# Maxima ring and exponential ring at attention's tail, expert bias, and the front of the delta rule

## The chip, the core and the metric

The program runs on one core of a Trainium2 chip. A core has five engines with instruction streams of their own: PE (TensorE, matrix products), DVE (VectorE), ACT (ScalarE), POOL (GpSimd) and SP (SyncE, here the issuer of nearly all DMAs). They meet only through semaphores. The metric is the device time of one execution in microseconds (us); lower is better.

## The reference, cut to what matters

The input x has 2 sequences of 1024 tokens with 128 channels. Four blocks are added to it in turn, each on a layernorm of x:

```
x = x + attention(layernorm(x))      # 16 heads of 8 channels, causal softmax, then Wo
x = x + experts(layernorm(x))        # 16 experts: each token goes to the one of highest score, at most 128 tokens each
x = x + delta_rule(layernorm(x))     # W_in, causal-like convolution of 4 taps, silu, projections, gated delta rule, norm, W_out
x = x + channel_mix(layernorm(x))    # shifted mixing, sigmoid gate, squared relu

# an expert:      y = relu(buf @ W1[e] + b1[e]) @ W2[e] + b2[e]
# the delta rule: S = S * exp(g_t);  u = beta_t * (v_t - k_t S);  S = S + k_t u;  o_t = q_t S
#                 x-half and z-half of layernorm(x) @ W_in are convolved; q, k, v, g, gates are projections of the x-half
```

## The kernel before, in words

All tensors stay in SBUF; PSUM has eight banks of 128 x 512 fp32. Each engine's instructions are written out by hand in one order, block after block (`a_` attention, `b_` experts, `c_` delta rule, `d_` channel mix), and waits on counting semaphores tie the streams together.

**Attention.** There are 16 groups, each one sequence half and four heads. A group has 4 or 8 key tiles; the list TILES holds all 96 tiles in order. For each group PE first makes score pieces (products L610, causal mask L616) and DVE takes their row maxima (L852, line of the reduction). POOL splits the maxima in three bf16 parts (`max_parts`, L502 to L505), PE turns them (`turn_max`, L625), ACT copies them (L765), and SP writes them as extra rows into the queries (`max_rows`, L448). Then PE makes score tiles that already have the maximum subtracted (`prob_pair`, L641, two banks at a time), ACT takes the exponential (`exp_piece`, L758), POOL zeroes the upper triangle on diagonal tiles (`mask_probs`, L510), and PE multiplies with the values (`times_v`, L660). A plan (LEAD) says how many pieces have been issued ahead of each tile; tile TAIL, number 81, is the one by which all maxima are issued. What DVE reads from PSUM goes through a ring of two bank pairs (VRING, `vpair`, banks 0 to 3), what ACT reads through a ring of three banks (SRING, `sbank`, banks 4 to 6). A step of the DVE ring waits until the step before the last has been read; a pair of the ACT ring waits until only one exponential is unread.

From tile 82 on the ring of DVE carries other work: the turned sums of a group (`turn_sums`, then `normalise` on DVE, L863), and for three of the four chunks of tokens the experts' routing: layernorm statistics (`ln_stats`) on DVE, the power -0.5 on POOL (`ln_power`, L252), the scaled rows on DVE (`ln_apply`, L260), then on PE `route` (L1044 and L1050) and `count_tokens`. When DVE has the places (`give_places`), POOL sends each block of 128 tokens to its expert's place in DRAM with an indirect DMA (`to_place`, L1017). POOL's stream is in this order: the three powers at tile 81, the split of the last group's maxima at tile 82, the masks at the diagonal tiles, and from tile 91 on two sends after each tile. The last chunk is routed after attention's end. SP's stream puts at group 8 the constants of the experts (`expert_constants`, L306 to L317): two fills of 1 MB, the gate's weights, the biases b2 (8 KB, into one partition) and the first four experts' weights. Its next step is `max_rows` of group 9.

**Experts.** For each expert PE turns its 128 rows (L1102), makes the hidden layer (L1086), and the answer (L1111) with one more product that adds b2 (L1112). DVE and ACT each do half of bias and relu (L1220, L1128), ACT copies the answer out (L1143), POOL scatters it (L1030). Weights are in four slots; SP loads the next when a slot's answer is done.

**Delta rule, front.** For each quarter (512 tokens) DVE adds the answers to x (L1227) and makes the statistics, POOL the power; then DVE scales all four quarters (L260), PE turns them (L267), ACT copies (L272), PE makes x-half and z-half with W_in (L1412, one bank each), ACT copies the eight results (L1608). DVE convolves the x-half of each sequence (L1723, L1725), ACT takes silu of it (L1611), PE projects chunks of 32 tokens in 11 groups (`project_chunks`, L1450, two banks), ACT copies each group (L1650). Every sequence is handled in two halves (hf); the second projections come after `gate_conv` (L1479, the z-half's convolution on PE). From the gram products (L1467) DVE solves a triangular system by 31 steps of substitution (L1802, L1804), turns it (L1812, `c_tt`), PE multiplies (`solve_products`, L1499), ACT copies (L1677), and so on through the states. Three times PE runs `keep_clock` (L1598): 112, 80 and 48 products of bf16 128 x 128 whose result nobody reads. The second and third start when DVE's substitution is four steps from its end (`c_fs`).

The three orders that the steps below follow:

```
POOL: if k == TAIL: ln_power x3 | max_parts at the tile before its group's turn | mask_probs | if k >= TAIL + 10: to_place x2
PE:   4 x ln_transpose, 8 x W_in, keep_clock(112), project_chunks(0), gate_sums, gram_products, gate_conv, project_chunks(1), keep_clock(80), solve_products(0)
ACT:  4 x ln_copy, 8 x copy of W_in's results, 2 x silu, copy_projections(0), decay_logs
```

## Time and profile before

| | |
|---|---|
| time before, median of 3 runs | 650.81 us (649.4 to 651.12) |
| the profiled execution's own time | 647.09 us |
| its span, first to last instruction | 645.3 us |
| busy PE / DVE / ACT / POOL | 470.8 / 413.8 / 298.6 / 142.7 us |
| mean granted clock of TensorE | 0.824 of full speed |

The span runs through four stages: attention to about 328 us, experts to 386, delta rule to 613, channel mix to the end. Busy shares are means over stages with different limits, so the steps below are read from the stage in which each edit lies: which wait ends last there. The granted clock has two levels, 1.00 (2.4 GHz) and 0.50 (1.2 GHz); a value between them is a stretch that holds both.

### The profile page before, as it was taken

To read this page: it belongs to the slowest core of one execution; us is meant where nothing else is said; L and a number is where in the kernel's file an instruction comes from. 1 tells how busy PE (TensorE), PEld (TensorE's weight loads), DVE (VectorE), ACT (ScalarE), POOL (GpSimd) and SP (SyncE) were. 2 spreads that over 40 slices of the span, in tenths; PEclk is the share of its full clock that TensorE was granted. 3 is DMA by queue.
4 is the path that set the end of the run, shared out by engine and by line. 5 is a ranking of instruction groups with operands and counts; after the bars stand their busy time and mean duration, and the time that the engine had idled before them with its cause. 6 is when DMAs were issued, how large, how long until landed. Compare 5 with 4: busy or idle time off the path is not lost.

```text
span 645.3 us, 18155 instructions
## 1 busy us (share of the span) xinstructions
PE 470.8 (73%) x7816; PEld 278.8 (43%) x7816; DVE 413.8 (64%) x799; ACT 298.6 (46%) x692; POOL 142.7 (22%) x249
## 2 busy tenths in 40 slices
PE   4778888886998999687419953948965778666455
PEld 2433343332333332132309842635555668465243
DVE  6785677784888988631222218659995998401597
ACT  2624576673787877556004421553314422223133
POOL 4013233212111122215322325106100800000020
PEclk9856999897999999888558985978978757885679
DMA  3688203095110000000025840000000000000002
GB/s 93 170 191 194 40 4 99 3 206 171 16 25 4 5 12 3 2 2 30 26 82 158 237 127 13 1 3 3 2 2 3 4 5 4 3 4 5 0 2 65
DMA packets 46695, 32.52 MB, mean 50 GB/s; under 512 B 9495, under 2 KB 44055, under 8 KB 46615
## 3 DMA queue, kind: packets, MB, share of 16 engines
q1 hardware_dynamic: 45592, 29.14, 18.6%
q0 software_dynamic: 1024, 2.23, 1.0%
q8 instruction: 62, 1.02, 0.7%
q14 instruction: 17, 0.14, 0.1%
HBM read 19.16 MB, written 11.80 MB: 48 GB/s over the span
## 4 chain that ended last, share of the span: by engine, by line
PE 44%; DVE 23%; ACT 9%; issue 7%; SPq 7%; DMA 7%; POOL 3%; DVEq 0%; ACTq 0%; POOLq 0%
PE ps L660 8%; PE ps L641 5%; DVE mx L852 5%; ACT PR L758 4%; PE ps L610 3%; DMA QS<-MT 3%; PE ps L1598 3%; PE ps L1086 3%; PE ps L1111 2%; DVE mt L1802 2%; PE ps L1544 2%; DMA Dk<-KP 2%; DVE bst L239 2%; PE ps L1568 2%; PE ps L1580 2%
## 5 line engine op out<-in xcount | busy, mean ns | idle before, releaser
L852 DVE TENSOR_REDUCE mx<-ps 128x2 f32<-128x1024 f32 (+3 forms) x160 | 172.2, 1114 | 51.4 <-PE ps L616 33.1
L758 ACT ACTIVATE PR<-ps 128x512 f32<-128x512 f32 (+3 forms) x384 | 167.4, 489 | 74.3 <-PE ps L641 71.3
L660 PE MATMUL ps<-PR,VX 128*9 128x256 f32 (+4 forms) x1408 | 102.4, 366 | 8.6 <-POOL PR L510 4.5
L641 PE MATMUL ps<-QS,KS 51*128 51x512 bf16 (+3 forms) x384 | 69.0, 356 | 20.3 <-DMA QS<-MT 9.2
L610 PE MATMUL ps<-KS,QS 48*128 48x512 bf16 (+3 forms) x384 | 66.9, 356 | 12.9 <-DVE mx L852 7.4
L510 POOL TENSOR_SCALAR_AFFINE_SELECT PR<-PR 128x512 f32<-128x512 f32 x64 | 40.8, 638 | 103.9 <-ACT PR L758 103.9
L641 PEld LDWEIGHTS ps<-QS,KS 51*128 51x128 bf16 x384 | 18.9, 94 | 87.7 <-ACT PR L758 62.7
L660 PEld LDWEIGHTS ps<-PR,VX 128*9 128x9 f32 x1408 | 21.5, 89 | 47.2 <-issue 19.4
L267 PE MATMUL ps<-ident,XN 128*128 128x128 f32 x48 | 12.4, 416 | 33.0 <-DVE XN L260 32.9
L1220 DVE TENSOR_SCALAR hs<-ps,b1T 128x128 f32<-128x128 f32 x32 | 9.7, 346 | 39.5 <-PE ps L1086 39.5
L616 PE MATMUL ps<-maskW,eyeW 64*128 64x128 bf16 (+1 forms) x512 | 34.0, 224 | 0.0
L616 PEld LDWEIGHTS ps<-maskW,eyeW 64*128 64x128 bf16 x512 | 26.9, 106 | 14.2 <-issue 4.3
L610 PEld LDWEIGHTS ps<-KS,QS 48*128 48x128 bf16 x384 | 20.0, 99 | 21.5 <-DVE mx L852 15.8
L1568 PE MATMUL ps<-Sx,AG 32*32 32x48 f32 x512 | 23.2, 262 | 7.6 <-issue 7.6
L1802 DVE TENSOR_TENSOR mt<-scr,Mp 128x31 f32<-128x31 f32 (+15 forms) x62 | 27.1, 438 | 2.1
L1683 ACT ACTIVATE Sx<-ps 128x48 f32<-128x48 f32 x64 | 13.1, 211 | 32.9 <-PE ps L1544 30.6
L1565 PE MATMUL ps<-Wd,KA 32*32 32x48 f32 x512 | 22.6, 262 | 4.7 <-issue 4.0
L1544 PE MATMUL ps<-Sx,AG 32*32 32x48 f32 x512 | 21.6, 252 | 5.0 <-ACT Sx L1683 2.7
L502 POOL CAST m<-mx 128x16 bf16<-128x16 f32 x16 | 3.2, 201 | 97.8 <-DVE mx L855 67.9
L267 PEld LDWEIGHTS ps<-ident,XN 128*128 128x128 f32 x48 | 8.5, 212 | 37.8 <-DVE XN L260 28.0
L252 POOL TENSOR_TENSOR rstd<-ve,neghalf 128x4 f32<-128x4 f32 x16 | 16.5, 1033 | 32.7 <-DVE ve L244 32.7
L1568 PEld LDWEIGHTS ps<-Sx,AG 32*32 32x32 f32 x512 | 19.4, 151 | 8.7 <-issue 8.6
(270 smaller groups left out, 891.4 us busy)
## 6 DMA issues: line engine op xcount, KB each, us to landing
W1s<-in_L_ffn_W_dram SPq DMA_DIRECT2D x16, 256.0 KB, 3.2
W2s<-in_L_ffn_W_dram SPq DMA_DIRECT2D x16, 256.0 KB, 4.0
QS<-Dq SPq DMA_DIRECT2D x6, 384.0 KB, 5.9
KS<-Dk SPq DMA_DIRECT2D x6, 384.0 KB, 9.5
Dq<-QP SPq DMA_DIRECT2D x4, 384.0 KB, 5.8
Dk<-KP SPq DMA_DIRECT2D x4, 384.0 KB, 6.3
BT<-places SPq DMA_DIRECT2D x4, 288.0 KB, 3.9
X<-in_L_attn_x_dram SPq DMA_DIRECT2D x4, 256.0 KB, 4.1
```

Source lines behind the costliest of these rows:

```text
L267: i = nc.tensor.transpose(bank(b)[:, j * P:(j + 1) * P], XN[:, 4 * q + j, 0:D], ident[:, :])
L510: nc.gpsimd.affine_select(out=o, in_=o, compare_op=ALU.is_ge, fill=0.0, base=0, pattern=[[0, HG], [1, P]], channel_multiplier=-1).then_inc ...
L610: mm = nc.tensor.matmul(o[:, j, z * w:z * w + w], QS[rows, 2 * b + c, g, a, qi * P:qi * P + P], KS[rows, 2 * b + k0 // QH, g, a, 0:w], sta ...
L616: mm = nc.tensor.matmul(o[:, j, z * w + w - P + 64 * h:z * w + w], eyeW[rows, at:at + P], maskW[rows, at + 64 * h:at + P], start=False, st ...
L641: nc.tensor.matmul(sbank(r + j)[:, 0:w], KS[rows, 2 * b + kb // QB, g, a, kb % QB * P:(kb % QB + 1) * P], QS[rows, 2 * b + c, g, a, QH - w ...
L660: mm = nc.tensor.matmul(bank(PVB)[32 * e:32 * e + HD + 1, 512 - w + lo:512 - w + lo + n_q], VX[:, b * BPB + kb, 4 * g + e, :], PR[:, tile_ ...
L758: nc.scalar.activation(PR[:, k % SLOTS, e, 0:w], sbank(r)[:, 0:w], ACT.Exp).then_inc(a_sr, 1)
L852: nc.vector.tensor_reduce(o, x, AX.X, ALU.max, negate=True).then_inc(a_vr, 1)
L1544: mm = nc.tensor.matmul(state_bank(k, b)[band(h), 0:DV], AG[band(h), hf, n, 0:32], Sx[band(h), b, k, :], start=False, stop=True)
L1565: nc.tensor.matmul(o[band(h), c % 8 * DV:(c % 8 + 1) * DV], KA2[band(h), hf, n, 32:64], Wd[band(h), hf, n, 0:DV], start=True, stop=False)
L1568: mm = nc.tensor.matmul(o[band(h), c % 8 * DV:(c % 8 + 1) * DV], AG[band(h), hf, n, 32:64], Sx[band(h), b, k, :], start=False, stop=True)
L1802: v.fence(nc.vector.tensor_tensor(m, Lp[:, r0, r0 + 1:CH].unsqueeze(2).to_broadcast([P, r, w]), Mp[:, r0, 0:w].unsqueeze(1).to_broadcast([ ...
```

## The change

- Attention's tail: from tile 82 on DVE's ring has one bank pair (0 and 1) and ACT's ring five banks (2 to 6). In DVE's ring a step then waits until the step right before it has been read (`vec_need`). A pair of ACT's ring is issued when three exponentials are still unread (`sca_need`); the first two steps in the new banks wait for all maxima.
- POOL: the three powers come at tile 82, behind the split of the last group's maxima; one send, not two, follows each of the last tiles; the last chunk's power stands four sends before the end of the first twelve.
- Experts: b2 is loaded to all 128 partitions (1 MB instead of 8 KB); the product that added it is gone; DVE adds it when it takes the answer out, ACT no longer copies the answer.
- Layernorm before the delta rule: DVE makes only a shift (minus mean times power) for each quarter, ACT scales the rows (Identity with scale and bias), quarter by quarter as they come.
- Front of the delta rule: quarter by quarter, two banks for the turned rows, two for the x-half, four for the z-half; the z-half's copies come later; convolution and silu go by half sequences; the second halves' silu stands between the first projections' copies and `decay_logs`. The pads of the convolution are set earlier by POOL. All three `keep_clock` and `c_fs` are gone.

Left out below are declarations, the same exchange of a wait in five more functions (`r - 1` or `r - 2` for `vec_need(r)` or `free_banks`), and the move of `gate` to another stack.

```diff
     for k, (n, i) in enumerate(TILES):
+        if k == TAIL + 1:
+            v0, s0 = len(vec), len(sca)
         sca += [("rows", m) for m in rows_due(k)]
...
+def vec_need(r):
+    return r if r >= VTAIL else r - 1
+def sca_need(r):
+    return r - 2 if r < STAIL else r - 4 if r >= STAIL + 2 else 0
...
-            sp.dma_start(b2r[:, :, :], t["L0_ffn_b2"].rearrange("(a e) d -> a e d", a=1)).then_inc(b_cw, 16)
+            sp.dma_start(b2t[:, :, :], t["L0_ffn_b2"].rearrange("(a e) d -> a e d", a=1).to_broadcast([P, E, D])).then_inc(b_cw, 16)
...
         def vpair(r):
-            return ps[:, 2 * (r % 2):2 * (r % 2) + 2, :]
+            return ps[:, 0:2, :] if r >= VTAIL else ps[:, 2 * (r % 2):2 * (r % 2) + 2, :]
         def sbank(r):
-            return bank(4 + r % 3)
+            if r < STAIL:
+                return bank(4 + r % 3)
+            at = (r - STAIL) % 5
+            return bank(2 + at if at < 2 else 4 + (STAIL + at - 2) % 3)
...
-                if k == TAIL:
+                if k == TAIL + 1:
                     for z in range(CHUNKS - 1):
                         ln_power(pool, 1, z, ORDER[z])
                 if key_tiles(GROUPS[n][1])[i][1] == key_tiles(GROUPS[n][1])[i][0] * P:
                     mask_probs(pool, n, i)
                 if k >= TAIL + 10:
-                    for j in range(sent, sent + 2):
-                        to_place(pool, j)
-                    sent += 2
+                    to_place(pool, sent)
+                    sent += 1
             for j in range(sent, EARLY):
+                if j == EARLY - 4:
+                    ln_power(pool, 1, CHUNKS - 1, ORDER[CHUNKS - 1])
                 to_place(pool, j)
...
-                pe.wait_ge(a_vr, r - 1)
+                pe.wait_ge(a_vr, vec_need(r))
...
+        def free_banks(pe, r0, r1):
+            if r0 < STAIL + 2 and r1 >= STAIL:
+                pe.wait_ge(a_vr, VTAIL)
+            if max(sca_need(r0), sca_need(r1)):
+                pe.wait_ge(a_sr, max(sca_need(r0), sca_need(r1)))
...
-                pe.wait_ge(a_sr, r - 1)
+                free_banks(pe, r, r + 1)
...
         def b_pool(pool, c):
-            ln_power(pool, 1, CHUNKS - 1, ORDER[CHUNKS - 1])
             for j in range(EARLY, NB):
                 to_place(pool, j)
...
             for q in range(4):
                 ln_power(pool, 2, q, q)
+                if q == 0:
+                    pool.wait_ge(b_x, 4)
+                    for x in (XC, ZC):
+                        nc.gpsimd.memset(x[:, :, 0:1], 0.0).then_inc(c_pad, 1)
+                        nc.gpsimd.memset(x[:, :, S + 1:S + 3], 0.0).then_inc(c_pad, 1)
...
-                nc.tensor.matmul(o, hs[:, e % 2, f, :], W2s[:, e % WSLOT, f, :], start=f == 0, stop=False)
-            nc.tensor.matmul(o, ones[0:1, :], b2r[:, e, :], start=False, stop=True).then_inc(b_y, 1)
+                mm = nc.tensor.matmul(o, hs[:, e % 2, f, :], W2s[:, e % WSLOT, f, :], start=f == 0, stop=f == FC - 1)
+            mm.then_inc(b_y, 1)
...
-                if e >= 1:
-                    answer_copy(act, e - 1)
-            answer_copy(act, E - 1)
...
-        def answer_copy(act, e):
-            act.wait_ge(b_y, e + 1)
-            nc.scalar.activation(YS[:, e, :], bank(4 + e % 2)[:, 0:D], ACT.Copy).then_inc(b_ys, 1)
+        def answer_out(dve, e):
+            dve.wait_ge(b_y, e + 1)
+            nc.vector.tensor_tensor(YS[:, e, :], bank(4 + e % 2)[:, 0:D], b2t[:, e, :], ALU.add).then_inc(b_ys, 1)
...
+                if e >= 1:
+                    answer_out(dve, e - 1)
+            answer_out(dve, E - 1)
...
                 ln_stats(v, q)
-                if q == 3:
-                    ln_apply(dve, 2, 0, 0)
-            for q in (1, 2, 3):
-                ln_apply(dve, 2, q, q)
+                if q:
+                    ln_shift(dve, q - 1)
+            ln_shift(dve, 3)
...
+        def ln_shift(dve, q):
+            dve.wait_ge(ln_rstd, 8 + q + 1)
+            j = slice(4 * q, 4 * q + 4)
+            nc.vector.scalar_tensor_tensor(shift[:, j], mv[:, j, 0], -1.0, rstd[:, j], ALU.mult, ALU.mult
+                                           ).then_inc(ln_sh, 1)
+        def ln_scale(act, q):
+            act.wait_ge(ln_sh, q + 1)
+            for j in range(4 * q, 4 * q + 4):
+                i = nc.scalar.activation(XN[:, j, 0:D], X[:, j, :], ACT.Identity, bias=shift[:, j:j + 1],
+                                         scale=rstd[:, j:j + 1])
+            i.then_inc(ln_xn, 1)
...
-            pool.wait_ge(c_xce, 8)
+            pool.wait_ge(c_xz, 4)
...
         def c_pe(pe):
-            for q in range(4):
-                ln_transpose(pe, 2, q, (0, 1, 2, 3)[q])
             pe.wait_ge(c_ld, C_LD)
             pe.wait_ge(b_ys, E)
+            ln_transpose(pe, 2, 0, 0)
             for q in range(4):
+                if q < 3:
+                    if q:
+                        pe.wait_ge(ln_xt, 4 + q)
+                    ln_transpose(pe, 2, q + 1, (q + 1) % 2)
                 pe.wait_ge(ln_xt, 4 + q + 1)
-                for w in range(2):
-                    n = 2 * q + w
-                    if n >= 4:
-                        pe.wait_ge(c_xce, n - 3)
-                    nc.tensor.matmul(bank(4 + n % 4), Win[:, w * D:(w + 1) * D], XT[:, 512 * q:512 * q + 512],
-                                     start=True, stop=True).then_inc(c_xc, 1)
-            pe.wait_ge(c_xce, 8)
-            keep_clock(112, 6)
+                cols = slice(512 * q, 512 * q + 512)
+                if q >= 2:
+                    pe.wait_ge(c_xce, q - 1)
+                nc.tensor.matmul(bank(2 + q % 2), Win[:, 0:D], XT[:, cols], start=True, stop=True).then_inc(c_xc, 1)
+                nc.tensor.matmul(bank(4 + q), Win[:, D:2 * D], XT[:, cols], start=True, stop=True).then_inc(c_xz, 1)
             project_chunks(pe, 0)
             gate_sums(pe, 0)
             gram_products(pe, 0)
             gate_conv(pe)
             project_chunks(pe, 1)
-            pe.wait_ge(c_fs, 1)
-            keep_clock(80, 6)
             solve_products(pe, 0)
             step_products(pe, 0)
             gate_sums(pe, 1)
@@ -1427,8 +1465,6 @@
             state_steps(pe, 0)
             for k in range(HC):
                 outputs(pe, k)
-            pe.wait_ge(c_fs, 2)
...
-                pe.wait_ge(c_xs, 1 if PJG * (g + 1) <= HC else 2)
+                pe.wait_ge(c_xs, 2 * hf + (1 if PJG * (g + 1) <= HC else 2))
...
             pe.wait_ge(c_dg, 1)
+            pe.wait_ge(c_zce, 4)
...
         def c_act(act, ca):
             act.wait_ge(c_ld, C_LD)
+            ln_scale(act, 0)
             for q in range(4):
-                ln_copy(act, 2, q, (0, 1, 2, 3)[q])
-            for n in range(8):
-                q, w = divmod(n, 2)
+                ln_copy(act, 2, q, q % 2)
+                if q < 3:
+                    ln_scale(act, q + 1)
                 b, o = divmod(512 * q, S)
-                act.wait_ge(c_xc, n + 1)
-                nc.scalar.activation((XC, ZC)[w][:, b, 1 + o:1 + o + 512], bank(4 + n % 4), ACT.Copy).then_inc(c_xce, 1)
-            for b in range(B):
-                act.wait_ge(c_cv, b + 1)
-                nc.scalar.activation(XS[:, b * S:(b + 1) * S], XS[:, b * S:(b + 1) * S], ACT.Silu).then_inc(c_xs, 1)
-            copy_projections(act, 0)
+                act.wait_ge(c_xc, q + 1)
+                nc.scalar.activation(XC[:, b, 1 + o:1 + o + 512], bank(2 + q % 2), ACT.Copy).then_inc(c_xce, 1)
+            conv_out(act, 0, 0)
+            copy_projections(act, 0, 0, 5)
+            conv_out(act, 1, 0)
+            for q in range(4):
+                b, o = divmod(512 * q, S)
+                act.wait_ge(c_xz, q + 1)
+                nc.scalar.activation(ZC[:, b, 1 + o:1 + o + 512], bank(4 + q), ACT.Copy).then_inc(c_zce, 1)
+            copy_projections(act, 0, 5, NG)
+            conv_out(act, 0, 1)
+            conv_out(act, 1, 1)
             decay_logs(act, ca, 0)
             inverse_norms(act, ca, 0)
             decays(act, 0)
...
-        def copy_projections(act, hf):
+        def conv_out(act, b, hf):
+            act.wait_ge(c_cv, 2 * b + hf + 1)
+            y = XS[:, b * S + hf * HT:b * S + hf * HT + HT]
+            nc.scalar.activation(y, y, ACT.Silu).then_inc(c_xs, 1)
...
-                dve.wait_ge(c_xce, 4 * b + 3)
-                y = XS[:, b * S:(b + 1) * S]
-                v.fence(nc.vector.tensor_scalar(y, XC[:, b, 0:S], cw[:, 0, 0:1], cb[:, 0:1], ALU.mult, ALU.add))
-                for j in range(1, 4):
-                    i = nc.vector.scalar_tensor_tensor(y, XC[:, b, j:j + S], cw[:, 0, j:j + 1], y, ALU.mult, ALU.add)
-                    if j < 3:
-                        v.fence(i)
-                i.then_inc(c_cv, 1)
+                dve.wait_ge(c_xce, 2 * b + 2)
+                for hf in range(2):
+                    o = hf * HT
+                    y = XS[:, b * S + o:b * S + o + HT]
+                    v.fence(nc.vector.tensor_scalar(y, XC[:, b, o:o + HT], cw[:, 0, 0:1], cb[:, 0:1], ALU.mult, ALU.add))
+                    for j in range(1, 4):
+                        i = nc.vector.scalar_tensor_tensor(y, XC[:, b, o + j:o + j + HT], cw[:, 0, j:j + 1], y,
+                                                           ALU.mult, ALU.add)
+                        if j < 3:
+                            v.fence(i)
+                    i.then_inc(c_cv, 1)
...
                 i = nc.vector.tensor_tensor(Mp[:, r0 + 1:CH, 0:w], Mp[:, r0 + 1:CH, 0:w], m, ALU.subtract)
-                if r0 == CH - 5:
-                    i.then_inc(c_fs, 1)
-                    dve.wait_ge(c_fs, hf + 1)
-                else:
-                    v.fence(i)
+                v.fence(i)
```

## Rows read from the trace of the kernel before

**Rows 1.** The page: chain of waits that ended last, share of span by engine.
```profile
PE 44%; DVE 23%; ACT 9%; issue 7%; SPq 7%; DMA 7%; POOL 3%; DVEq 0%; ACTq 0%; POOLq 0%
```
**Rows 2.** Timeline, 262 to 276 us: start, us, engine, line, operation; idle before it.
```profile
268.70 0.30 PE L625 MATMUL ps<-identb,m 128*48 128x128 bf16 x1 [4.58 <-POOL m L505]
...
269.45 0.25 DVE L863 RECIPROCAL RC<-ps 128x16 f32<-128x16 f32 x1
...
274.89 0.66 PE L1044 MATMUL ps<-ident,XN 128*128 128x128 f32 x4
```
**Rows 3.** Windows of 2 us: busy PE, PEld, DVE, ACT, POOL; clock, DMA share, GB/s.
```profile
268.00:270.00 2.00, 1.30 (x11) 0.34 (x11) 1.97 (x8) 0.63 (x2) 0.51 (x3) 0.50 0.04 8
...
274.00:276.00 2.00, 2.00 (x24) 0.76 (x22) 0.41 (x1) 1.17 (x3) 0.64 (x1) 0.82 0.00 0
```
**Rows 4.** Timeline, 290 to 309 us: the last exponentials and the masks.
```profile
291.27 9.92 ACT L758 ACTIVATE PR<-ps 128x512 f32<-128x512 f32 x20 [2.04 <-PE ps L641]
...
298.02 0.64 POOL L510 TENSOR_SCALAR_AFFINE_SELECT PR<-PR 128x512 f32<-128x512 f32 x1 [1.59 <-ACT PR L758]
...
307.22 0.65 POOL L510 TENSOR_SCALAR_AFFINE_SELECT PR<-PR 128x512 f32<-128x512 f32 x1
```
**Rows 5.** Timeline of SP's queue, 120 to 160 us.
```profile
145.46 0.29 SPq L310 DMA_DIRECT2D b2t<-in_L_ffn_b_dram  x1
...
153.35 1.54 SPq L448 DMA_DIRECT2D QS<-MT  x2
```
**Rows 6.** Timeline of PE, 140 to 158 us.
```profile
156.36 0.61 PE L641 MATMUL ps<-QS,KS 51*128 51x512 bf16 x2 [6.38 <-DMA QS<-MT]
```
**Rows 7.** Windows of 2 us around the loads of the experts' constants.
```profile
146.00:148.00 2.00, 2.00 (x26) 0.45 (x22) 1.79 (x2) 1.67 (x5) 0.64 (x1) 1.00 0.48 118
...
152.00:154.00 2.00, 0.00 (x0) 0.00 (x0) 0.00 (x0) 0.00 (x0) 1.44 (x8) 0.50 1.12 368
```
**Rows 8.** Timeline, 340 to 362 us: bias product of one expert, and the next operation.
```profile
346.07 0.48 PE L1112 MATMUL ps<-b2t,ones 1*128 1x128 f32 x2
346.48 0.14 PEld L1102 LDWEIGHTS ps<-ident,BT 128*128 128x128 f32 x1
```
**Rows 9.** Groups by line, experts' stretch (338 to 382 us): busy us, mean ns of one; idle before.
```profile
L1220 DVE TENSOR_SCALAR hs<-ps,b1T 128x128 f32<-128x128 f32 x32 | 9.7, 346 | 39.5 <-PE ps L1086 39.5
```
**Rows 10.** Window in the middle of the experts.
```profile
350.00:360.00 10.00, 10.00 (x80) 9.04 (x79) 2.44 (x8) 4.66 (x16) 4.00 (x5) 1.00 0.83 239
```
**Rows 11.** Chain of waits in order of time, 384 to 460 us: start, us, what.
```profile
396.30 3.45 DVE XN L260 x12
...
402.00 8.16 PE ps L1412 x16
...
410.83 6.43 PE ps L1598 x112
...
418.89 7.50 PE ps L1450 x208
```
**Rows 12.** Groups by line, delta rule (400 to 560 us).
```profile
L1725 DVE SCALAR_TENSOR_TENSOR W2s<-XC,cw,W2s 128x1024 f32<-128x1024 f32 x6 | 7.7, 1285 | 0.2
...
L1608 ACT ACTIVATE XC<-ps 128x512 f32<-128x512 f32 x4 | 2.4, 598 | 1.9 <-PE ps L1412 1.9
...
L1611 ACT ACTIVATE W2s<-W2s 128x1024 f32<-128x1024 f32 x2 | 2.1, 1057 | 3.7 <-DVE W2s L1725 3.7
```
**Rows 13.** Timeline, 430 to 490 us: gate convolution, end of the substitution, its products.
```profile
443.17 3.70 PE L1479 MATMUL ps<-ZC,dgw 128*128 128x512 f32 x8
...
476.87 1.94 DVE L1812 STREAM_TRANSPOSE KT<-Mp 128x1024 f32<-128x1024 f32 x1
...
481.90 3.59 PE L1499 MATMUL ps<-R,KT 32*32 32x80 f32 x192
```
**Rows 14.** Timeline, 534 to 560 us: the same of the second halves.
```profile
539.07 1.94 DVE L1812 STREAM_TRANSPOSE KT<-Mp 128x1024 f32<-128x1024 f32 x1
...
542.64 4.74 PE L1499 MATMUL ps<-R,KT 32*32 32x80 f32 x250
```

36 lines of the change are left out of this document (16 added, 20 removed).

## The prediction

> **What bounds the kernel now.** The times come first: the profiled execution took 647.09 us, its span 645.3; the median of the runs is 650.81. The sum below is made against 647.09 and then laid on the median. The page's chain [rows 1] puts 44% on PE and no other engine over a quarter: no single engine is the limit, each stage must be read for the wait that ends last in it. So I went through the chain of waits in order of time, and at each edited place through timeline and windows of 2 us. Five places matter.
>
> *Attention's tail.* PE stood 4.58 us, until 268.70, for POOL's split of the last group's maxima, which POOL did behind three powers [rows 2]. After the pause the clock was at 0.50 and came back about 274.6 [rows 3]. At the end the last 20 exponentials run without a gap to 301.2, but POOL's four masks lie at 298.02 to 307.22, six sends between them [rows 4]: POOL sets the end. *Group 9.* PE stood 6.38 us, until 156.36, for SP's rows of maxima [rows 6], issued at 153.35, behind the experts' constants [rows 5]. *Experts.* PE without a gap, 80 matmuls in 10 us [rows 10]. *Front of the delta rule.* Scaling, W_in, 112 products of `keep_clock`, projections, one after the other [rows 11]. *Substitutions.* Their end on DVE, then PE [rows 13, 14].
>
> **The change part by part.**
>
> *b2 for all partitions.* It lies in SP's queue between the fills and what group 9 waits for [rows 5]. 1 MB at the best rate of these loads, 368 GB/s [rows 7], is 2.8 us; the DMA engines were only 0.48 busy at 146 to 148 [rows 7], which covers about 1 us, and the last rows of maxima landed just after the weights. No row shows a broadcast of 8 KB rows from DRAM. Lower bound 0 (all in the gap, group 9 limited by SP's own issue), upper +7.9 (8.9 at the 118 GB/s of the emptier window, less the gap). I take +1.5: 2.8 less the gap, by the row of 368, since that one shows loads of the same kind in a full queue. The Trainium skill ("DMA: Bandwidth & Descriptors", section Bandwidth) lists 6.15 us for a load of 1 MB; by that alone this term would be some +4.8 and the sum 3.3 us worse, and the row with 368 GB/s does not agree with it. Everything behind 156.36 shifts by this term, as PE, ACT and DVE all wait there.
>
> *Tail.* (a) With the split ahead of the powers, POOL is done with it near 263.5 and PE's 4.58 us go [rows 2]. What is late next: `route` of the first chunk now needs the step right before it to be read, the normalise of group 13, which DVE begins at 269.45 [rows 2] behind its scaled rows; nothing moves that. So `route` starts at 270.0 instead of 274.89 [rows 2]: -4.85. Queued behind it on PE are the exponentials' next tiles; ACT runs dry for some 1.4 us there, within that figure. (b) From `route` to the last 20 exponentials, at 291.27, are 16.4 us. PE binds for half of this (three small tiles with a `route` each), ACT for the rest; five banks and a clock that does not drop give perhaps 1.0, and the single bank pair takes some 0.6 back, since the turned sums of group 14 must wait for three steps of `give_places`. Net -0.4 (bounds +1.5 and -3). (c) Between first and last mask there are 9.2 us [rows 4] with three masks of 0.65 and six sends: (9.2 - 1.95) / 6 = 1.2 each. Three sends fewer: -3.7. The sends that are put off (places 5 to 11) lie beside the last chunk's way through sums, heads, projection and statistics; four of them come behind the last power, some 4.9 us, beside the routing of that chunk. Their cost is nothing as long as that chunk's scaling, two `route` steps, choice and count last 4.9 us; without this cover up to 4.9 would be paid. Sum of the tail: -9.0.
>
> *Experts.* The bias product takes PE from 346.07 to 346.48 [rows 8], 0.41, with no gap before or after. Sixteen of them: -6.6. DVE's add replaces ACT's copy; its price is near DVE's 0.35 for the same 128 x 128 [rows 9], in a stretch where DVE idles 39.5 us [rows 9]. DVE has its two relu halves first, so nothing that PE needs next is queued behind the add. The weights: an expert is 8 + 8 + 2 + 1 = 19 matmul records, and 80 in 10 us [rows 10] make 2.4 us an expert, at 0.83 DMA share 2.0 of DMA time; the new period is 2.0. So DMA is next; 368 GB/s was reached, 239 run here [rows 7, 10]. I take -6.2, bounds -6.6 and -2.
>
> *Layernorm and front.* Now the end of statistics to the end of the projections is 396.30 to 426.39 [rows 11], 30.1 us. New: ACT scales the first quarter near 391.5 (after the second quarter's statistics, two quarters, an estimated 5 us, ahead of 396.30 [rows 11]), four operations of about 0.3 (DVE's own took 3.45 / 12 = 0.29 [rows 11]; ACT's is not shown, bounds 0.15, a quarter of a 512-wide copy [rows 12], and 0.6), 1.2 a quarter. But ACT takes copy, scaling and the x-half's copy in one order: each later quarter needs turned rows (0.66 at full clock [rows 2], 1.1 to 1.3 at half), x-half (8.16 / 8 = 1.02 [rows 11] at mixed clock, so some 0.86 or 1.7), two copies of 0.6 [rows 12] and the scaling 1.2: 4.0 us at full clock, 5.3 at half. With the first product at 398.4 the last x-half is copied at 409 to 413. DVE's convolution, now 512 wide (about 0.7 for each of the 1.285 [rows 12]), keeps pace. Then silu's table and the first half, projections 9.13 us (417.26 to 426.39 [rows 11]) in two parts with another silu between them, and the z-half's four copies (2.4 [rows 12]) in ACT's queue ahead of copies that free PE's two banks, about 0.8 of stall. `decay_logs` gets two more half silus in front, 1.06 together [rows 12]. What goes: DVE's scaling, the W_in queue, and what of `keep_clock`'s 6.43 [rows 11] outlasts the first silu. At full clock `decay_logs` begins 2.7 us earlier than now, at half clock some 2.8 later. PE has 60% of work in the loop at full clock, 85% at half, so it will warm and may lose it again. I take -1.0; the rest of the chain is as before.
>
> *Substitutions.* Now the turned matrix is ready at 478.81 and the products begin at 481.90 [rows 13]: 3.1 us are `keep_clock`'s overhang. Without it they begin at 478.85, at half clock. In the row 192 products take 3.59 [rows 13], 0.0187 each; at half 0.037. Warming as after 268.7 (some 4 to 6 us of dense work [rows 3]) leaves 0.6 to 1.0 of the 3.1; -0.7. For the second halves 541.01 against 542.64 [rows 14]: 1.6 earlier at half speed, which is 0. Bounds together -2 and +3.
>
> Pads and memsets on POOL lie in its idle time between powers: 0.
>
> Sum: 1.5 - 9.0 - 6.2 - 1.0 - 0.7 = -15.4. 647.09 - 15.4 = 631.7; on the median, 650.81 - 15.4 = **635.4 us**.
>
> **The rivals.**
>
> A. *Cold front.* The loop and the projections run at half clock for most of their time, since PE pauses in each quarter: front +2.8, sum -11.6, 639. For it: a pause dropped the clock to 0.50 for 6 us [rows 2, 3]. Against: that pause was 4.58 us, the loop's are some 1.6, between wide products.
>
> B. *Experts bound by DMA.* Period 2.25 instead of 2.0: -2.4, sum -11.6, 639. For it: 2.0 us of DMA time an expert [rows 10]. Against: 368 GB/s.
>
> C. *The tail stays with POOL or PE.* Five banks do nothing (PE, not the banks, limits the small tiles), and one more wait on the single pair costs 3 us: tail -5.6, sum -12.0, 639. This is also the case that the banks do not do what they are named for; the gain is then that of POOL's order alone.
>
> D. *Slower: a cold PE through the delta rule.* Mechanism: without the fills PE never comes back to full clock between 392 and 485. Front at half clock: projections 18.3 instead of 9.13 [rows 11], with the slow loop `decay_logs` comes 9.4 late. The gate convolution, 3.70 a quarter [rows 13], becomes 7.4, four quarters with ACT's pauses 33, and the second projections 18: from 443.17 that is 494, past the substitution's end at 478.81, which hid both; products then start 12 later than now, and take 3.6 more. 1.5 - 9.0 - 6.2 + 9.4 + 12 + 3.6 = +11.3: 662. It decides from the point at which that PE queue outlasts the substitution. Against: dense work of 6 us brought the clock back [rows 3], and gram products and gate convolution are dense. The Trainium skill ("TensorE: Matmul & The Clock Gate", part 1) says that half rate is the default and activity lifts it; by that rule each removed fill is a loss, and D or A is where it leads. The trace agrees with the rule at 268 and 274, and shows no pause as long as D needs.
>
> **How the numbers follow.** Forecast 0.60 (all terms near their size: own range 631 to 640), A 0.16, B 0.09, C 0.10, D 0.05. Range 628 to 643: below it the bounds of tail and front add up (another 7 us), above it A, B and C in pairs. Differences under 0.3% (2 us) cannot be told from no change here. Forecast, A, B and C are all faster by more; D is slower; a pair of A to C with b2 at its slow end could reach no change. Faster 0.92, same 0.03, slower 0.05.
>
> **What would show it.** Timeline near 263: POOL's split ahead of the powers, `route` at 270 and waiting for normalise. Masks about 2 us apart, the last near 299. Group 9 waits 1 to 2 us longer for its rows. L1111 followed directly by L1102, period near 2.0 and DMA share near 1. Last copy of the x-half at 409 to 413 on the old clock, and the granted clock in the windows of that loop and of the first projections. Products of the first solve right behind the turned matrix. I am wrong in the tail if the masks still come late though POOL is free; in the front if the clock is 0.50 for all projections; at group 9 if the wait grows by 4 us.

## The result, and the profile after

The changed kernel took 645.19 us (median of 17 runs, 639.89 to 652.11) against 650.81 us before (17 runs, 648.57 to 654.43): ratio 0.990, 95% interval 0.9876 to 0.9923. It is faster, by 5.6 us; the forecast was 15.4 us, and 645.19 lies above the range of 628 to 643. Three of its 17 runs (650.28, 650.81 and 652.11), more than 1.5% above its fastest, count as a slower state: the ratio leaves them out, and without the profile of 650.28 us no mean of the table below moves by more than 0.3 us.

The changed kernel has two profiles, one at 650.28 us and a second one at 643.35 us. The lines below come from the second, nearer to the median; the first is used for its stretches. The second one's page: span, then busy time of each engine, then the clock in 40 slices.

```profile
span 641.6 us, 17628 instructions
PE 450.1 (70%) x7544; PEld 261.3 (41%) x7544; DVE 416.1 (65%) x811; ACT 298.4 (47%) x694; POOL 141.7 (22%) x249
PEclk9957798998899999976658886878968757875679
```

PE is busy some 20 us less than the 470.8 of before, and the span of these two profiles is only 3.7 us shorter: what PE no longer does was not what each stage waited for.

One profile is one execution, so I divided every profile of this study at the same landmarks of its timeline and compared stretches. An average over the changed kernel's profiles takes in those of the experiments below wherever a stretch is not one that the experiment edits; how many is in the last column. (One of the five in the third row, the lowest, loads b2 inside that stretch; without it the mean is 141.9.)

| stretch | before (2 profiles) | changed, mean (lowest to highest) | forecast | measured | profiles |
|---|---|---|---|---|---|
| start to the issue of the first fill | 131.1, 134.9 | 132.9 (131.3 to 135.9) | 0 | -0.1 | 12 |
| to PE's first product of group 9 | 25.2, 25.5 | 27.2 (26.3 to 28.6) | +1.5 | +1.8 | 8 |
| to the first of the last four masks | 141.7, 141.6 | 141.4 (139.2 to 144.9) | -5.25 | -0.3 | 5 |
| to the last mask | 9.2, 9.2 | 5.4 (5.40 to 5.42) | -3.7 | -3.8 | 12 |
| to the first hidden product | 31.3, 31.3 | 30.9 (30.7 to 31.1) | 0 | -0.4 | 12 |
| experts, to the last answer | 41.1, 41.5 | 38.3 (37.6 to 40.3) | -6.2 | -3.0 | 9 |
| to the first sum with the answers | 6.3, 6.2 | 6.1 (5.9 to 6.25) | 0 | -0.2 | 12 |
| front, to `decay_logs` | 40.9, 39.1 | 40.3 (39.5 to 40.8) | -1.0 | +0.3 | 12 |
| solves, to the first product of `mix_heads` (L1617) | 130.8, 130.8 | 130.1 (129.1 to 131.1) | -0.7 | -0.6 | 10 |
| to the last product of `mix_heads` | 57.2, 57.6 | 58.5 (57.3 to 60.7) | 0 | +1.1 | 12 |
| rest | 30.5, 30.5 | 30.5 | 0 | 0 | 12 |

The measured column adds up to -5.2 us, near the -5.6 of the medians. Two rows hold most of what is missing: the middle of attention's tail (5.0 us) and the experts (3.2 us).

**The tail.** PE's timeline, second profile of the changed kernel: start, us, line, operation; idle before it and what ended it. Compare [rows 2].

```profile
271.11 0.62 PE L687 MATMUL ps<-PR,VX 128*9 128x256 f32 x8
274.60 1.10 PE L1074 MATMUL ps<-ident,XN 128*128 128x128 f32 x4 [2.87 <-DVE ON L891]
275.63 0.50 PE L668 MATMUL ps<-QS,KS 51*128 51x384 bf16 x2
...
288.69 1.89 PE L687 MATMUL ps<-PR,VX 128*9 128x512 f32 x8 [0.89 <-ACT OT L799]
...
292.70 1.09 PE L698 MATMUL ps<-ident,OT 128*128 128x128 f32 x4 [1.14 <-DVE pose L1218]
293.72 0.61 PE L668 MATMUL ps<-QS,KS 51*128 51x512 bf16 x2
294.26 1.04 PE L687 MATMUL ps<-PR,VX 128*9 128x256 f32 x8
295.23 0.61 PE L668 MATMUL ps<-QS,KS 51*128 51x512 bf16 x2
```

The pause of 4.58 us behind POOL is gone, as forecast, and the first routing tile comes 4.5 us earlier against group 9 (114.0 instead of 118.5). But a pause of 2.87 us now stands right ahead of it, for the normalise of group 13 (L891), and two stops follow, 0.89 for ScalarE and 1.14 for the places (L1218). The windows show the clock around them (busy PE, PEld, DVE, ACT, POOL; clock, DMA share, GB/s):

```profile
272.00:280.00 8.00, 5.41 (x42) 2.73 (x46) 3.42 (x11) 2.49 (x6) 1.27 (x2) 0.79 0.00 0
280.00:288.00 8.00, 7.80 (x90) 3.76 (x82) 3.94 (x13) 5.15 (x14) 1.27 (x2) 0.81 0.01 3
```

and, in shorter windows:

```profile
284.00:288.00 4.00, 3.80 (x38) 1.34 (x37) 2.52 (x9) 2.94 (x6) 0.49 (x1) 0.61 0.02 6
288.00:292.00 4.00, 2.87 (x12) 0.36 (x12) 0.91 (x2) 1.97 (x5) 0.00 (x0) 0.50 0.00 0
292.00:296.00 4.00, 3.30 (x20) 1.18 (x24) 2.29 (x10) 1.89 (x5) 1.21 (x1) 0.50 0.00 0
296.00:300.00 4.00, 4.00 (x38) 0.67 (x30) 0.00 (x0) 3.24 (x7) 0.00 (x0) 0.68 0.05 18
```

At 0.50 a pair of score products and the product with the values take 1.51 us (293.72 to 295.23), while the two exponentials take 1.08, and ScalarE waits for PE between two pairs:

```profile
295.93 1.08 ACT L785 ACTIVATE PR<-ps 128x512 f32<-128x512 f32 x2 [0.48 <-PE ps L668]
```

PE, not ScalarE, sets the pace of the last tiles until about 298. Before, the last 20 exponentials ran without a gap [rows 4]. The kernel before has a fall of the clock here as well, which [rows 3] end too early to show; it is over at 292:

```profile
284.00:288.00 4.00, 2.76 (x32) 0.67 (x30) 2.30 (x9) 3.49 (x7) 0.00 (x0) 0.62 0.03 6
288.00:292.00 4.00, 3.69 (x16) 1.08 (x16) 1.25 (x3) 1.96 (x5) 0.00 (x0) 0.52 0.00 0
292.00:296.00 4.00, 3.53 (x41) 0.86 (x40) 1.94 (x9) 3.82 (x8) 1.73 (x2) 1.00 0.05 18
```

That is 16.9 us behind its routing tile; in the changed kernel the clock is back at 298.5, 23.9 us behind. POOL's end went as forecast: its masks stand 1.8 us apart.

```profile
301.01 0.63 POOL L530 TENSOR_SCALAR_AFFINE_SELECT PR<-PR 128x512 f32<-128x512 f32 x1 [5.46 <-ACT PR L785]
...
306.42 0.64 POOL L530 TENSOR_SCALAR_AFFINE_SELECT PR<-PR 128x512 f32<-128x512 f32 x1
```

**Group 9.** The timeline of SP and PE: the load of b2 is issued between the fills and the weights, the rows of maxima at 157.81, and PE stands 7.92 us (6.38 before [rows 6]).

```profile
147.09 0.43 SPq L325 DMA_DIRECT2D b2t<-in_L_ffn_b_dram  x1
...
157.81 1.54 SPq L467 DMA_DIRECT2D QS<-MT  x2
...
160.72 0.61 PE L668 MATMUL ps<-QS,KS 51*128 51x512 bf16 x2 [7.92 <-DMA QS<-MT]
```

**Experts and front.** A window of the experts (columns as above):

```profile
350.00:360.00 10.00, 8.66 (x78) 8.40 (x76) 4.22 (x14) 4.24 (x14) 3.99 (x5) 1.00 0.87 261
```

ScalarE's timeline in the front: the four scalings of a quarter (L1274), and the last copy of the x-half.

```profile
402.07 1.64 ACT L1274 ACTIVATE XN<-X,shift,rstd 128x128 f32<-128x128 f32 x4
...
408.79 0.60 ACT L1639 ACTIVATE XC<-ps 128x512 f32<-128x512 f32 x1 [1.48 <-PE ps L1454]
```

PE, which had no gap in this stretch before [rows 10], now idles 1.3 us of 10, with more bytes moved (261 GB/s for 239). The x-half is there at 409.4; the answers are first added 2.5 us earlier in this profile than in the one of before, so this is 411.9 on the old clock, inside the forecast's 409 to 413. But a quarter's scaling takes 1.64 us where the forecast had 1.2.

### The profile page after: what moved, and what is told of

Same layout as the page of the kernel before. It is cut to its first block, busy times and chain, and to the rows that moved or that the text cites. A ratio compares the mean times of both kernels' runs of the same rounds, so it can differ in the third digit from the quotient of the medians.

```text
span 648.5 us, 17628 instructions
## 1 busy us (share of the span) xinstructions
PE 462.2 (71%) x7544; PEld 268.0 (41%) x7544; DVE 415.9 (64%) x811; ACT 298.3 (46%) x694; POOL 141.7 (22%) x249
## 4 chain that ended last, share of the span: by engine, by line
PE 38%; DVE 28%; ACT 11%; SPq 7%; issue 7%; DMA 7%; POOL 2%; DVEq 0%; ACTq 0%
PE ps L687 8%; PE ps L668 5%; DVE mx L879 4%; DVE mt L1847 4%; DVE Mp L1849 3%; ACT PR L785 3%; PE ps L630 3%; PE ps L1116 3%; DMA QS<-MT 3%; PE ps L1141 2%; PE ps L1617 2%; PE ps L1536 2%; DMA Dk<-KP 2%; DVE bst L255 2%; DVE XN L276 1%
## 5 line engine op out<-in xcount | busy, mean ns | idle before, releaser
L687 PE MATMUL ps<-PR,VX 128*9 128x256 f32 (+4 forms) x1408 | 103.9, 371 | 6.7 <-ACT OT L799 4.0
L668 PE MATMUL ps<-QS,KS 51*128 51x512 bf16 (+3 forms) x384 | 70.3, 362 | 21.9 <-DMA QS<-MT 13.5
L1536 PE MATMUL ps<-R,KT 32*32 32x80 f32 x512 | 15.1, 302 | 14.7 <-DVE KT L1853 12.2
L1617 PE MATMUL ps<-XC,WS 128*128 128x512 f32 x16 | 12.6, 960 | 15.8 <-DVE XC L1881 11.4
```

The costliest lines, as they stand in the source:

```text
L668: nc.tensor.matmul(sbank(r + j)[:, 0:w], KS[rows, 2 * b + kb // QB, g, a, kb % QB * P:(kb % QB + 1) * P], QS[rows, 2 * b + c, g, a, QH - w ...
L687: mm = nc.tensor.matmul(bank(PVB)[32 * e:32 * e + HD + 1, 512 - w + lo:512 - w + lo + n_q], VX[:, b * BPB + kb, 4 * g + e, :], PR[:, tile_ ...
L1536: mm = nc.tensor.matmul(bank(g % 2)[band(h), i * RW:(i + 1) * RW], KT2[band(h), n, :], R[band(h), n, :], start=True, stop=True)
L1617: mm = nc.tensor.matmul(bank(2 + b), WS[:, j, :], x[:, b * HC:(b + 1) * HC, :].rearrange("p n t -> p (n t)"), start=j == 0, stop=j == 1)
```

## The experiments

**A second profile of each kernel.**

Expected of the changed kernel: 

> The changed kernel as it is, for a second profile and as the measure of the other three. Theory: the gain is cut in two places, in attention's tail, where PE's pause has only moved (2.85 us for the normalise of group 13, right ahead of the small routing tiles, which then run at a clock of 0.50 for some 20 us), and behind the solves, where the clock stays at 0.50. Then this profile shows again a pause of 2 to 3 us ahead of the first routing tile, and first to last mask 5.4 us apart; time 0.985 to 0.993 of before. Rival: the gain was lost ahead of group 9, where the changed profile was already 4.6 us late at 133.6 us in code that nothing touched; then this is a matter of the single execution, and here the issue of group 8's maxima lies near 129 again, as before.

Expected of the kernel before: 

> The kernel before once more, for a second profile of it. Its first profile (647.09) lies 3.7 us under its median, while its code up to the first fill is that of the changed kernel: first fill issued at 131.1 us there, at 131.3 to 135.9 in five profiles of the changed kernel and its variants. If that is scatter of the early part, this profile issues the fill somewhere in 131 to 135 as well and its time is nearer 650; then a part of what the profiles seem to lose early is no cost of the change. Rival: the change slows the early part by where its tiles lie in SBUF; then the fill stands at 131 again.

Measured: the changed kernel 646.3 us (10 runs, 0.9933 of before, 0.9897 to 0.9969), first fill issued at 133.99, a pause of 2.87 us, masks 5.4 us apart. The kernel before: 649.26 us (8 runs, ratio 0.9997), first fill at 134.86. So the start scatters by 4 us in code that nothing touched, in either kernel, and the first profile of before was an early one. No cost of the change shows there (132.9 us in the mean for 133.0).

**b2 behind group 9.**

```diff
-            sp.dma_start(b2t[:, :, :], ...)          # in expert_constants
+                if n == 9:                           # behind max_rows(sp, 9)
+                    sp.dma_start(b2t[:, :, :], ...)
```

Expected: 

> The 1 MB load of b2 is issued behind the maxima of group 9 instead of ahead of them. If the load delays group 9 (the two profiles give 24.3 us from the first fill's issue to the landing before, 26.5 after: 2.2 us), this is 2 to 2.5 us faster than the changed kernel (0.996 to 0.997 of it), and the wait of group 9 is back at 6.4 us. Rival, the load lies in a gap and the 2.2 us are scatter of the fills: same time.

Measured: 641.02 us (5 runs, ratio 0.9888, 0.9836 to 0.994). Fill to group 9: 26.1 us, and 24.6, 25.5 and 24.4 in the three later kernels that load b2 there too, mean 25.1, against 27.2 with the load ahead. The load costs 2.0 us, and all of it can be had back by its place in SP's queue (before: 25.2 and 25.5). The times alone do not separate this kernel from the changed one.

**Where the tail's gain went.** Four kernels.

*Normalise first.*

```diff
                         ln_stats(v, ORDER[z])
+                    normalise(dve, v, TILES[TAIL + 1][0] - 1)   # and no longer behind ln_apply
                     for z in range(CHUNKS - 1):
                         ln_apply(dve, 1, z, ORDER[z])
```

Expected: 

> VectorE normalises group 13 ahead of scaling the three chunks instead of behind it, so that the single bank pair is read some 3 us earlier. If PE's pause of 2.85 us ahead of the routing tiles is the place where the tail's gain went, the pause shrinks to about 0.6 us (the first chunk's four scalings), the clock holds, and the last 20 exponentials begin some 5 us earlier: 4 to 6 us faster than the changed kernel. If only the pause counts and the clock falls anyway: 2 us faster. Rival, POOL or ScalarE set the end: no change, the masks stand where they stood.

Measured: 641.16 us (4 runs, ratio 0.9869, 0.9821 to 0.9917); group 9 to first mask 137.7 us, 3.7 under the mean. PE's timeline: the pause of 2.9 us has become two of 0.74; the stop for the places stays. The clock is at 1.00 from 272 to 280 and falls at 282.8, to be back at 296.4: the gain lies between the 2 us that were expected if the clock falls anyway and the 4 to 6 if it holds.

```profile
273.20 0.63 PE L1075 MATMUL ps<-ident,XN 128*128 128x128 f32 x4 [0.74 <-DVE XN L276]
...
276.20 0.66 PE L1075 MATMUL ps<-ident,XN 128*128 128x128 f32 x4 [0.74 <-DVE XT L1178]
...
290.63 1.09 PE L698 MATMUL ps<-ident,OT 128*128 128x128 f32 x4 [1.13 <-DVE pose L1219]
```

*Fill in the pause.*

```diff
+            if j == 0:
+                for i in range(48):
+                    nc.tensor.matmul(bank(1)[:, 0:P], identb[:, :], identb[:, :], start=True, stop=True)
             pe.wait_ge(a_vr, vec_need(r))            # in route
```

Expected: 

> The changed kernel with 48 products that nobody reads (about 2.75 us by the row of 112 in 6.43) ahead of the first routing tile, in the bank that nobody reads there, while it waits for the normalise. If the clock that falls behind the pause is what costs, the clock stays at 1.00 through the routing tiles (272 to 285 us) and the exponentials begin 2 to 3 us earlier: 2 to 3 us faster than the changed kernel. Rival: the pause itself costs, or the half clock of 285 to 298 us comes from the later stops: within 1 us.

Measured: 643.1 us (6 runs, ratio 0.9895, 0.9854 to 0.9936); group 9 to first mask 137.5 us. PE's timeline:

```profile
271.45 2.85 PE L1071 MATMUL ps<-identb 128*128 128x128 bf16 x48
274.37 0.66 PE L1077 MATMUL ps<-ident,XN 128*128 128x128 f32 x4
...
289.96 1.09 PE L698 MATMUL ps<-ident,OT 128*128 128x128 f32 x4 [1.14 <-DVE pose L1221]
```

The windows of the same stretch (columns as above):

```profile
272.00:280.00 8.00, 7.93 (x104) 5.36 (x101) 3.79 (x11) 3.49 (x10) 1.48 (x3) 1.00 0.00 0
280.00:288.00 8.00, 6.15 (x78) 3.08 (x77) 3.35 (x11) 5.41 (x13) 1.06 (x2) 1.00 0.01 3
288.00:296.00 8.00, 6.87 (x50) 1.79 (x48) 3.19 (x11) 4.56 (x9) 1.21 (x1) 0.57 0.04 11
```

The routing tile starts no earlier (274.37 to 274.60, both 113.9 us behind group 9), yet 272 to 288 us run at 1.00 instead of 0.79 to 0.81, and the stretch is 3.9 us shorter than the mean, 2.8 shorter than in the profile shown above. So the clock behind the pause costs, and not the pause alone. It falls again from 288 on. The times do not separate this kernel from the changed one (0.9895 for 0.990 and 0.9933); the reading rests on the stretch of one profile.

*Old rings.*

```diff
 VRING, SRING, VTAIL, STAIL = ring_tables()
+VTAIL = STAIL = 10 ** 6
```

Expected: 

> The changed kernel with the old rings to the end: two bank pairs for VectorE, three banks for ScalarE; POOL's new order stays. Theory: in the tail the five banks cost more than they give, since with a single pair the first routing tile must wait until group 13 is normalised (2.85 us of pause) and the turned sums of group 14 until the places are read (1.15 us). Then here the first routing tile starts 0.6 to 0.8 us behind the last product ahead of it, the stretch from it to the first of the last four masks is 23 us as before, not 25 to 28, and the kernel is 2 to 5 us faster than the changed one. Rival: the five banks carry ScalarE over these stops; then this is 1 to 3 us slower than the changed kernel.

Measured: 638.83 us (6 runs, 635.18 to 639.78), ratio 0.9813 (0.977 to 0.9857), clear of the changed kernel's 0.990; group 9 to first mask 135.9 us. PE's timeline:

```profile
272.20 0.62 PE L688 MATMUL ps<-PR,VX 128*9 128x256 f32 x8
272.75 0.66 PE L1075 MATMUL ps<-ident,XN 128*128 128x128 f32 x4
273.34 0.34 PE L669 MATMUL ps<-QS,KS 51*128 51x384 bf16 x2
...
288.87 1.11 PE L699 MATMUL ps<-ident,OT 128*128 128x128 f32 x4
289.92 0.43 PE L669 MATMUL ps<-QS,KS 51*128 51x512 bf16 x2
290.28 0.62 PE L688 MATMUL ps<-PR,VX 128*9 128x256 f32 x8
```

Neither of the two stops exists: a step of two pairs waits only for the step before the last. The routing tile follows its neighbour without a gap. The clock falls here too, without these stops, but it is back at 290, 17.3 us behind the routing tile, as in the kernel before:

```profile
280.00:284.00 4.00, 3.13 (x44) 1.72 (x40) 2.47 (x9) 2.58 (x7) 0.64 (x1) 0.90 0.02 6
284.00:288.00 4.00, 3.22 (x21) 0.46 (x20) 0.37 (x3) 2.73 (x6) 0.00 (x0) 0.50 0.00 0
288.00:292.00 4.00, 3.84 (x28) 1.28 (x27) 3.19 (x11) 2.65 (x5) 0.28 (x1) 0.74 0.00 0
```

*One pair, three banks.*

```diff
 VRING, SRING, VTAIL, STAIL = ring_tables()
+STAIL = 10 ** 6
```

Expected: 

> The changed kernel with the single bank pair for VectorE and the old three banks for ScalarE, two banks idle: it splits the loss that the old rings took away (group 9's answer to the first of the last four masks: 139 to 142 us with the new rings, 135.9 with the old). Theory: the single pair alone costs, by the waits for the normalise (2.9 us) and for the places (1.1 us), and the five banks give nothing, since PE at half clock limits the tiles behind: then this lies within 1 us of the changed kernel, 139 to 142 us in that stretch. Rival: the five banks do cover a part; then 2 us or more slower than the changed kernel, over 143 us.

Measured: 641.4 us (6 runs, ratio 0.9898, 0.985 to 0.9947); group 9 to first mask 139.0 us. PE's waits from 262 to 300 us (in total, times, longest):

```profile
PE ps L669 <- ACT PR L786: 2.8, 9, 0.5
PE ps L699 <- DVE pose L1219: 1.1, 1, 1.1
PE ps L1075 <- DVE ON L892: 1.0, 1, 1.0
```

The routing tile starts as late as with five banks (113.7 us behind group 9 for 114.0), and PE waits 1.0 us there instead of 2.87: the five banks let it run ahead of ScalarE (no such waits in its four tiles before), only to come sooner to the same wait. The single pair costs about 3 us (139.0 to 135.9), 1.1 ahead of the routing tile and 2.0 behind it; the five banks give nothing that these runs can show, and make the pause longer.

*All profiles beside each other.* The clock settles the account. This is the stretch from the first routing tile to the first of the last four masks, with the mean clock granted in it, of all fourteen profiles of this study, the later experiments included:

| kernel | clock | us |
|---|---|---|
| old rings and b2 behind group 9 | 0.92 | 22.7 |
| before, twice | 0.85, 0.85 | 23.1, 23.1 |
| old rings; W2 in larger pieces; the same with the third fill | 0.85, 0.85, 0.85 | 23.2, 23.2, 23.2 |
| fill in the pause, from 274.37 | 0.86 | 23.6 |
| b2 behind group 9 (new rings) | 0.80 | 25.1 |
| one pair, three banks | 0.80 | 25.2 |
| normalise first | 0.73 | 25.7 |
| changed, second profile; both fills put back | 0.68, 0.68 | 26.4, 26.5 |
| changed, first profile | 0.63 | 27.9 |
| experts with half the weights (tail as changed) | 0.56 | 30.8 |

The stretch goes with the clock, whatever the rings: at 0.80 it is the same with three banks as with five. Five profiles with one and the same tail scatter from 25.1 to 30.8 us, in the order of their clocks. That the clock is the cause, and not the other way round, is shown, in one profile, by the fill, which changed nothing but what PE does in the pause.

**Experts with half the weights.** Experts 4 to 15 use the W2 that is in their slot; only W1 is loaded, and the output is wrong.

```diff
-            sp.dma_start(W2s[:, s, :, :], ...)
+            if e < WSLOT:
+                sp.dma_start(W2s[:, s, :, :], ...)
...
-                pe.wait_ge(b_w[e % WSLOT], 32 * (e // WSLOT + 1))
+                pe.wait_ge(b_w[e % WSLOT], 32 + 16 * (e // WSLOT))
```

Expected: 

> The changed kernel in which experts 4 to 15 load only W1 and use the W2 that lies in their slot: half of the weights' bytes from the fifth expert on, so the output differs. If the DMAs limit the experts (DMA share 0.94 to 1.00 in 4 us windows, PE idle 4 to 5 us of the stage), the stretch from the first hidden product to the last answer falls from 37.7 to 40.3 us to 33 to 34 (16 times 1.9, plus 2 for the slow first two): 4 to 6 us faster. Rival: ScalarE's copy of the turned rows or VectorE's add is late; then the stretch stays at 37 us or more.

Measured: 641.23 us (4 runs, ratio 0.9849, 0.9792 to 0.9905); the experts 33.3 us, 5.0 under the mean. The same window as above:

```profile
350.00:360.00 10.00, 10.00 (x92) 10.00 (x91) 4.94 (x17) 4.96 (x17) 5.30 (x6) 1.00 0.61 167
```

PE has no gap any more in the whole stage (2.7 to 4.5 us in the nine profiles with all loads), with ScalarE and VectorE doing all that they did. The loads are the limit. (This profile's tail was the slowest of all, 144.9 us from group 9 to the first mask, in code that it shares with the changed kernel, at the lowest clock of the table above.)

**A version that beats both.** The old rings and b2 behind group 9.

Expected: 

> The changed kernel with the old rings and b2 loaded behind the maxima of group 9, as a version that should beat both kernels: the old rings alone gave 0.981 of before, b2 behind group 9 took some 1.2 us from fill to group 9's answer (27.3 to 26.1): 0.979 of before, 636 to 638 us. Rival: b2's load, moved, meets the loads of group 10; then no better than the old rings alone (0.981 to 0.983).

Measured: 635.15 us (6 runs, 634.39 to 638.17), ratio 0.9799 (0.9755 to 0.9844): some 13 us under the kernel before, of which the changed kernel has 5.6.

**W2 in larger pieces, on top of that version.** The biases b1 follow the new order of the hidden units; that part is left out here.

```diff
-            ... t["L0_ffn_W2"][e].rearrange("(c p) d -> p c d", p=P)
+            ... t["L0_ffn_W2"][e].rearrange("(p c) d -> p c d", p=P)
...
-                                          W1s[:, e % WSLOT, f * P:(f + 1) * P], BTT[:, e % 2, :],
+                                          W1s[:, e % WSLOT, f:FF:FC], BTT[:, e % 2, :],
```

Expected: 

> The version with the old rings and the late b2, and W2 laid out so that each partition reads one piece of 2 KB instead of four of 512 bytes: hidden unit 4p + c stands in chunk c at partition p, so W1's columns are taken in steps of four and b1 comes in pieces of 16 bytes, behind the maxima of group 9. If the size of W2's pieces sets the rate that limits the experts (a W2 load lands after 4.3 to 4.7 us, a W1 load of the same 256 KB in rows of 2 KB after 3.5 to 3.8), the stretch from the first hidden product to the last answer falls from 38.3 us (mean of nine) to 34 to 36.5, and the kernel to 0.974 to 0.978 of before. Rival: bytes, not pieces, limit the loads, or PE loads W1 in steps of four more slowly: 38 us or more there, no faster than 0.980.

Measured: 643.91 us (12 runs, ratio 0.9892, 0.9857 to 0.9926), slower than its base (0.9799); the experts 46.5 us. The rival's second half holds. Instructions of the hidden product, this kernel and then its base (shortest, median, longest ns):

```profile
L1121 PEld LDWEIGHTS ps<-BTT,W1s x128: 307/330/337, 330.5 to 374.6; 128*128 128x128 f32 x128
L1121 PE MATMUL ps<-BTT,W1s x128: 392/397/602, 330.5 to 374.7; 128*128 128x128 f32 x128
```

```profile
L1118 PEld LDWEIGHTS ps<-BTT,W1s x128: 186/192/338, 328.4 to 365.0; 128*128 128x128 f32 x128
L1118 PE MATMUL ps<-BTT,W1s x128: 275/275/579, 328.4 to 365.1; 128*128 128x128 f32 x128
```

Whether larger pieces alone would help stays open: PE became the limit first.

**Fills put back,** in two ways: the second and third `keep_clock` in the changed kernel, and the third alone in the kernel just shown (where the count waited for is 1). The lines that raise `c_fs` on VectorE are left out.

```diff
+            pe.wait_ge(c_fs, 1)
+            keep_clock(80, 6)       # left out in the second kernel
             solve_products(pe, 0)
...
+            pe.wait_ge(c_fs, 2)
+            keep_clock(48, 6)
             solve_products(pe, 1)
```

Expected of both fills: 

> The changed kernel with the second and third keep_clock put back (80 products ahead of the first solve's products, 48 ahead of the second's), the front without its 112. If the half clock behind the solves costs time (in the changed profile the state steps and outputs from 541 us to the end are 4.4 us longer than before, the first solve 0.8 us shorter), this is 2 to 4 us faster than the changed kernel and its clock from 475 to 510 us is near 1. Rival, these are accidents of one execution and fills cost what they cover: within 1 us, or 1 us slower for the overhang of the first fill (3.1 us before).

Expected of the third alone: 

> The same version with the third keep_clock alone put back (48 products, ahead of the second solve's products). The changed kernels took 18.95 to 19.8 us from the second substitution's last step to the outputs' second part, the two profiles of before 18.0 and 18.8, the kernel with both fills 18.4. If the half clock in these products costs, this stretch is 18.0 to 18.6 here and 19 to 19.8 in its partner; time within 1 us of the partner, 0 to 1 us faster. Rival: the fill only takes its own time: 19 to 20 us in both.

Measured: both, 644.39 us (10 runs, ratio 0.9935, 0.99 to 0.9969), the changed kernel beside it 0.9933; the third alone, 643.61 us (12 runs, ratio 0.9911, 0.9883 to 0.9939), its partner 0.9892. With both, the clock is 1.00 from 530 to 545 us (0.75 without) and the second solve to L1617 takes 18.4 us for a mean of 19.3; the first solve pays it back by its overhang, so that `decay_logs` to L1617 is 130.0 for 130.1. The third alone takes 19.4: nothing. My theory that the half clock behind the solves costs 2 to 4 us fell.

## Why the prediction was wrong

The sign and most places were right, the size was not: -15.4 forecast, -5.6 measured.

- **b2: right.** +1.8 for +1.5; by its place in the queue 2.0.
- **Tail (a), POOL's order: right.** -4.5 for -4.85, and the next wait was the one named, the normalise of group 13. That wait comes from the single pair: with the old rings the routing tile comes 5.9 earlier.
- **Tail (b), the rings: the step that failed most.** It read "five banks and a clock that does not drop give perhaps 1.0, and the single bank pair takes some 0.6 back", net -0.4. Routing tile to first mask took 25.1 to 30.8 us in five profiles instead of 23.1, +4.2 in the mean: outside the bounds of +1.5 and -3. The clock that was not to drop stood at 0.56 to 0.80 in this stretch, for 0.85 before. I had (a) end at a wait and did not ask what the pause ahead of that wait does to the clock, though [rows 3] showed it for the pause that was to go: the pause was not removed but cut from 4.58 to 2.87 us and moved in front of the smallest tiles, where PE at 0.50 is the limit. Nor did I see that the clock falls there in the kernel before as well, 10 us behind the routing tile. And what the single pair takes back here was put at 0.6; alone, with three banks, it takes 2.0 behind the routing tile (25.2 for 23.2), where the clock is 0.80 for 0.85, and 1.1 more ahead of it. The old rings take 23.2 and 22.7 there; with the pause filled, the same stretch from 274.37 takes 23.6.
- **Tail (c), the sends: right.** -3.8 for -3.7.
- **Experts: mis-sized.** The step "368 GB/s was reached ... I take -6.2" failed; rival B, bound by DMA at -2.4, was what happened (-3.0). The 368 of [rows 7] was a window of 2 us; in the experts a window of 10 us with the engines 0.87 busy holds 261. With half the bytes the stretch fell to 33.3, so the product's 0.41 us did lie on PE's path, and the loads took its place.
- **Front: mis-sized, by little more than the scatter.** +0.3 for -1.0, with the order of events as forecast. The two profiles of before differ by 1.8 us here, 39.1 at a granted clock of 0.81 and 40.9 at 0.77; the changed ones take 39.5 at 0.80 to 0.83 (four) and 40.6 to 40.8 at 0.76 to 0.79 (eight). At like clocks the two kernels are within 0.4 us, so the forecast gain is not there, and no loss is shown. The term that was off: scaling a quarter on ScalarE takes 1.64 us, not 1.2; for four quarters that is 1.8 us, more than the 1.3 that are missing. That this is the whole reason is a sum and was not tested. The price of one operation was taken from VectorE's row. The Trainium skill ("ScalarE: Activation LUTs", section What ACT_TABLE_LOAD costs) gives 186 ns plus 0.833 ns an element and 93 ns for each per-partition operand; by estimate 479 ns here with scale and bias, and the trace agrees with 485.
- **Substitutions: right.** -0.6 for -0.7, with a scatter of 1 us either way. The first solve's products start 52.0 us behind `decay_logs` for 55.1 and 55.8 before, and the slower solves behind them give most of it back, as forecast. The fills put back gain or lose nothing beyond it.
- **State steps: open.** +1.1 in code that is the same. The two profiles of before hold 57.2 and 57.6, twelve of the changed code 57.3 to 60.7, and fills ahead do not bring it back (58.8 and 59.7). The three longest (60.7, 59.8 and 59.7) are those with the lowest clock, 0.62 to 0.63; the others stand at 0.64 to 0.68. Why the clock differs there stays open.

So rivals C and B came true together, one of the pairs that the prediction put above its range: by its own terms 635.4 + 3.4 + 3.8 = 642.6; the front and the state steps, 1.3 and 1.1 more, lead to 645.0. That this meets 645.19 so closely is in part luck: the tail missed by 4.9 us, not 3.4, and the experts by 3.2, not 3.8. Rivals A and D did not happen: the front at mixed clock (0.76 to 0.83, for 0.77 and 0.81) took as long as before, and the substitution still hid what follows.

## What to carry to other kernels

A pause that is taken away must be followed to the next wait of that engine, and what stands behind that wait must be priced at the clock that the new pause leaves: filling a stop of 2.9 us, with the tiles behind it starting no earlier, gave back about 3 to 4 us. More banks for one ring, paid with the other ring's second buffer, move a wait to the neighbour; ask of each step which reader it now waits for directly. Where two limits lie close (PE and the loads, both near 2.0 us an expert by the rows of before), take the window in which the transfers ran in this stage, not their best rate elsewhere.
